# Scales and gate by 32x32 block turns and DMA, logits halves summed from PSUM, fewer passes for bias, logits and b's q/k/v

## What was changed

A head pair's scale stays two columns per tile, in a block padded to 32 columns; VectorE turns the 32x32 blocks, one DMA writes the turned rows to DRAM, another reads them back spread over 64 partitions each. The gate is split in a rounded part and a rest, turned in the same way and placed by four DMAs in SBUF, three rows per head, against three rows of the bias in fp32r, so that the bias product has fp32r operands. The logits take two products per tile, with both halves of the weight side by side in one, and VectorE adds the halves out of PSUM. Attention b's q/k/v becomes three fp32r products with split operands in place of one fp32 product. In attention a the subtraction of the maximum and the normalisation go from VectorE to GpSimd. The slots differ between the two halves, the loops over periods are unrolled, and the second ffn layer's x is held in the place of the first's.

```diff
@@ GpSimd: scale and gate
-                nc.gpsimd.tensor_tensor(scale_w[:, :, :, :], gate[...].to_broadcast([P, NT, 2, FD]),
-                    recip[...].to_broadcast([P, NT, 2, FD]), ALU.mult).then_inc(scale_ready, 1)
+                nc.gpsimd.tensor_tensor(scale[:, :, 0:2], gate[:, :, 2 * p:2 * p + 2],
+                    recip[:, p % 2, :, :].rearrange("p a t -> p t a"), ALU.mult).then_inc(scale_ready, 1)
+            def gate_split(n):
...
+                nc.gpsimd.tensor_copy(gate_parts[:, :, 0:3:2, :], gate[...].to_broadcast([P, NT, 2, FH]))
+                nc.gpsimd.tensor_tensor(gate_parts[:, :, 1, :], gate[:, :, :],
+                    gate_parts[:, :, 0, :].bitcast(fp32), ALU.subtract).then_inc(gate_parts_ready, 1)
+            def a_subtract(m, g):      # was on VectorE
...
+            def a_normalise(m):        # was on VectorE
...
@@ VectorE
+            def scale_turn(n, p):
...
+                nc.vector.transpose(scale_turned[:, p % 2, :], scale[:, :, :].rearrange("p t c -> p (t c)"))
+                if part == 2:          # gate
...
+                    nc.vector.transpose(gate_turned[:, :], gate_parts[...])
+                if name == "logits":
...
+                    nc.vector.reduce_sum(g_sum[:, :, :], parts, AX.X).then_inc(g_sum_ready, 1)
+                    if e == B_XT_LO:
...
+                        nc.vector.tensor_tensor(b_xt_lo[:, :], side[:, :], b_xt_hi[:, :].bitcast(fp32), ALU.subtract)
@@ SyncE
+            def scale_out(n, p):
...
+                for a in range(2):
+                    sp.dma_start(scale_rows[p % 2, a].rearrange("(i c) -> i c", i=QUADRANTS),
+                                 scale_turned[a:P:QUADRANT, p % 2, :]).then_inc(scale_rows_ready, 16)
+            def scale_in(n, p):
+                sp.wait_ge(scale_rows_ready, 32 * (k + 1))
...
+                sp.dma_start(scale_t[:, p % 2, :], bass.AP(src.tensor, src.offset, [[T, 2], [0, FD], [1, T]]))
+            def place_gate(n):
...
+                for i in range(QUADRANTS):
+                    sp.dma_start(gate_t[0:3 * FH, :]..., gate_turned[i * QUADRANT:i * QUADRANT + 3 * FH, :]...)
@@ ScalarE
-                if name == "gate_t":
-                    nc.scalar.activation(gate_t[0:FH, :], misc[0:FH, :], ACT.Copy)
-                if name[:5] == "scale":
-                    nc.scalar.activation(scale_t[:, :], misc[:, :], ACT.Copy)
@@ TensorE
-                        last = split_product(misc[:, t * FH:(t + 1) * FH], tile_of(xt_hi, t), tile_of(xt_lo, t),
-                                             ws_hi[:, :], ws_lo[:, :])
-                if name == "gate_t":
-                        last = nc.tensor.transpose(misc[0:FH, t * P:(t + 1) * P], gate[:, t, :], ident[:, :])
-                if name[:5] == "scale":
-                        last = nc.tensor.transpose(tile_of(misc, t), scale_w[:, t, :, :]..., ident[:, :])
+                        nc.tensor.matmul(dst, tile_of(xt_hi, t), ws_both[...], start=True, stop=False)
+                        last = nc.tensor.matmul(dst[:, 0:FH], tile_of(xt_lo, t), ws_both[:, 0, :],
+                                                start=False, stop=True)
-                nc.tensor.matmul(tile_of(side, t), gate_t[:, t * P:(t + 1) * P], bo[:, :], start=True, stop=False)
+                nc.tensor.matmul(tile_of(side, t), gate_t[:, t * P:(t + 1) * P], bo_rows[:, :], start=True, stop=False)
+                if layer == "b":
+                    split_product(side[:, 0:3 * C], tile_of(b_xt_hi, t), tile_of(b_xt_lo, t), b_w_hi[:, :], b_w_lo[:, :])
@@ slots (first of the two new sets)
-        PV_SLOTS = {3: "3-", 13: "0", 19: "1", 26: "2"}; RECIP_SLOTS = {0: "3-", 7: "0", 17: "1", 22: "2"}
-        OUT_SLOTS = {6: "3-", 17: "0", 19: "1", 30: "2"}
+            pv={4: "3-", 13: "0", 20: "1", 26: "2"}, scale={0: "3-", 9: "0", 16: "1", 23: "2"},
+            turn={4: "3-", 10: "0", 19: "1", 24: "2"}, out={10: "3-", 17: "0", 24: "1", 31: "2"},
@@ every engine
-            with pe.Fori(0, A_LOOP) as k:
+            for k in range(0, A_LOOP):
                 period(a_period(k))
```

More of the change, by code:

```diff
@@ L111, in bass_hybrid_attention_ffn_kernel @@
         probs_t = sb("probs_t", [P, 4, NT, T])
-        recip = sb("recip", [P, 2, NT])
-        scale_w = sb("scale_w", [P, NT, 2, FD])
-        scale_t = sb("scale_t", [P, T])
+        recip = sb("recip", [P, 2, 2, NT])
+        scale = sb("scale", [P, NT, QUADRANT])
+        scale_turned = sb("scale_turned", [P, 2, NT * QUADRANT])
+        scale_t = sb("scale_t", [P, 2, T])
         out_t = sb("out_t", [P, NP, T])
@@ new lines, in bass_hybrid_attention_ffn_kernel @@
+        class Places:
+            misc: dict
+            pv: dict
+            scale: dict
+            out: dict
+            wo: dict
+            wo_add: int
+            gate: tuple
+            marks: tuple
+            turn: dict
+            place_gate: int
+            norm: int
+            rstd: int
+            xn: int
+            store: int
+        FIRST_PLACES = Places(
+            misc={0: "q1", 2: "k1", 5: "v0", 6: "v1", 7: "v2", 8: "v3", 9: "q2", 11: "k2", 15: "q3", 18: "k3", 20: "xt+", 23: "logits+", 24: "q0+", 26: "k0+"},
+            pv={4: "3-", 13: "0", 20: "1", 26: "2"}, scale={0: "3-", 9: "0", 16: "1", 23: "2"}, out={10: "3-", 17: "0", 24: "1", 31: "2"},
+            turn={4: "3-", 10: "0", 19: "1", 24: "2"},
+            wo={13: (0, 1), 15: (2, 3)}, wo_add=15, gate=(3, 8, 11), marks=(3, 8),
+            place_gate=12, norm=14, rstd=14, xn=17, store=18)
@@ new lines, in bass_hybrid_attention_ffn_kernel @@
+        SECOND_PLACES = Places(
+            misc={0: "q1", 3: "k1", 5: "v0", 6: "v1", 7: "v2", 8: "v3", 9: "q2", 11: "k2", 15: "q3", 18: "k3", 20: "xt+", 23: "logits+", 24: "q0+", 26: "k0+"},
+            pv={3: "3-", 13: "0", 21: "1", 27: "2"}, scale={0: "3-", 8: "0", 17: "1", 22: "2"}, out={10: "3-", 18: "0", 23: "1", 31: "2"},
+            turn={2: "3-", 9: "0", 18: "1", 25: "2"},
+            wo={14: (0,), 15: (1, 2), 16: (3,)}, wo_add=16, gate=(2, 6, 11), marks=(3, 8),
+            place_gate=12, norm=13, rstd=12, xn=17, store=12)
@@ L281, in runs @@
+        REST_VALUES, REST_SUMS, REST_RECIP, REST_NORMALISE = (37, 38, 39, 40), (36, 39), 40, 40
+        REST_OT, REST_FC, REST_ADD = 42, 43, 43
+        FIRST_NORM = 14
+        G_SPLIT = 10
+        G_SIDE_RSTD, G_SCORES, G_VALUES = 13, (17, 20, 23, 23), (26, 29, 34, 34)
+        G_SUBTRACT, G_NORMALISE = (25, 28), 36
+        G_REST_VALUES = (34, 36, 36, 36)
+        G_MASKS = (34, 35, 35, 38, 38, 38, 38)
+        TREE_SCORES, TREE_VALUES = (0,), ()
         def runs(phase, task):
@@ L293, in seq_of, with places_of, misc_number @@
             return n, task
-        ORDER = {ph: [t for t in MISC_SLOTS.values() if runs(ph, t)] for ph in ("start", "first", "loop", "last")}
-        ORDER["start"] = ["xt+", "q0+", "k0+", "logits+"]
-        ORDER["tail"] = ["scale3-"]
+        START_MISC = ("xt+", "q0+", "k0+", "logits+")
         START_BANK = {"xt": misc, "q0": turned[0], "k0": turned[1], "logits": misc}
[L301 to L312, removed]
+        def places_of(n):
+            return FIRST_PLACES if n < B - 1 else SECOND_PLACES
+        MISC_ORDER = [(-1, task) for task in START_MISC]
+        for n in range(PERIODS):
+            MISC_ORDER += [(n, task) for _, task in sorted(places_of(n).misc.items())
+                           if not (n == LAST and task[-1] == "+")]
+        MISC_ORDER += [(PERIODS, "scale3-")]
+        def misc_number(n, task):
+            return MISC_ORDER.index((n, task))
         def misc_read(n, task):
@@ L320, in misc_read, with misc_before @@
                 return v_ready, s * NT + (int(name[1]) + 1)
-            if name[:5] == "scale":
[L322 to L332, removed]
+            return {"xt": xt_lo_ready, "logits": g_sum_ready}[name], s + 1
+        def misc_before(n, task):
+            at = misc_number(n, task)
+            return misc_read(*MISC_ORDER[at - 1]) if at else None
         OWN_SCORES, OWN_VALUES = (0, 2), (3,)
@@ L451, in side_read @@
                 return b_qt_ready, m + 1
+            if task == "xt" and layer == "b":
+                return b_xt_lo_ready, m + 1
             return {"xt": s_xt_ready, "ot": s_ot_ready}[task], side_seq(layer, m) + 1
@@ L481, in side_qkv_of, with halved_at, summed_view @@
             return s_qkv_odd if isinstance(m, int) and m == 1 else s_qkv
+        raw_b_w = out_t[:, NP - 1, 0:3 * C]
+        HALVED = [(0, t) for t in sorted(TREE_SCORES)] + [(1, t) for t in sorted(TREE_VALUES)]
+        def halved_at(m, kind, t):
+            if m < A_AHEAD or (kind, t) not in HALVED:
+                return None
+            return (m - A_AHEAD) * len(HALVED) + HALVED.index((kind, t))
+        def summed_view(prod, kind):
+            return prod.rearrange("p (h t d) -> p h t d", h=AH, t=AH) if kind == 0 else \
+                prod.rearrange("p (h d t) -> p h d t", h=AH, d=AD)
         def a_scores_product(engine, q_src, k_src, dst):
```

(167 more changed lines are left out.)

302 lines of the change are left out of this document (185 added, 117 removed).

## The program it belongs to

```python
# x: (8, 512, 128) f32
x = x + attn_a(layernorm(x))   # per token: 16 heads of 8, softmax over the 16 heads, @ Wfc.T
x = x + ffn(layernorm(x))
x = x + attn_b(layernorm(x))   # causal linear attention in buckets of 64, 16 heads of 8
x = x + ffn(layernorm(x))

def ffn(x):                    # 8 heads of 64, T = 512, gate keeps the 3 best heads
    s = sigmoid(x @ Ws);  scores = s where s is among the top 3 of its 8, else 0
    attn = softmax(q @ k.T / 8);  out = attn @ v              # per head, 512 x 512
    proj = out @ Wo + bo                                      # per head
    return sum over heads of proj * scores
```

## The kernel as it stood

| | before |
|---|---|
| time, median of 3 | 1200.48 us |
| profiled execution, its own time | 1200.29 us |
| its span | 1198.6 us |
| granted TensorE clock, mean | 0.98 |
| TensorE busy | 1110.6 us (93%) |
| ScalarE busy | 850.5 us (71%) |
| VectorE busy | 843.9 us (70%) |
| GpSimd busy | 445.5 us (37%) |
| chain that ended last | TensorE 73%, VectorE 15%, issue 5%, ScalarE 4% |

### Profiler output for the unedited kernel

How to read it: one execution, slowest core, us unless ns; L and a number is a source line. 1 busy time by engine, 2 the same in 40 slices (tenths; PEclk the granted TensorE clock), 3 DMA queues, 4 the chain that set the end, 5 groups by cost and what they waited for, 6 DMA issues and landing times.

```text
span 1198.6 us, 21078 instructions
## 1 busy us (share of the span) xinstructions
PE 1110.6 (93%) x6568; PEld 781.5 (65%) x6568; DVE 843.9 (70%) x1647; ACT 850.5 (71%) x2018; POOL 445.5 (37%) x280
## 2 busy tenths in 40 slices
PE   3368899998989989899999999999999999999998
PEld 2245576675756657576677767677776767767665
DVE  7896978969698796975656666565666656565543
ACT  4166777867776786778778687877868787686774
POOL 7784838559384774930202121030211103021100
PEclk8589999999999999999999999999999999999999
DMA  4023322323323323332332333233243233234340
GB/s 123 0 63 71 88 66 68 88 48 83 88 55 76 83 59 76 88 73 60 89 71 61 88 88 70 70 88 73 67 96 88 63 77 88 66 76 97 89 98 9
DMA packets 56597, 88.85 MB, mean 74 GB/s; under 512 B 8552, under 2 KB 15216, under 8 KB 56560
## 3 DMA queue, kind: packets, MB, share of 16 engines
q1 hardware_dynamic: 56560, 88.38, 31.3%
HBM read 3.68 MB, written 2.10 MB: 5 GB/s over the span
## 4 chain that ended last, share of the span: by engine, by line
PE 73%; DVE 15%; issue 5%; ACT 4%; POOL 1%; DVEq 0%; DMA 0%; ACTq 0%; POOLq 0%
PE heads_out L1469 17%; PE turned L1454 14%; PE scores L1446 8%; PE scores L1447 7%; PE side L1482 4%; DVE neg_max L1029 4%; DVE a_s L1081 4%; PE misc L1391 3%; PE misc L1393 3%; PE misc L1392 3%; PE side L1505 3%; DVE s_o L1115 2%; ACT probs L778 2%; PE misc L1418 2%; PE side L1493 1%
## 5 line engine op out<-in xcount | busy, mean ns | idle before, releaser
L1029 DVE TENSOR_REDUCE neg_max<-scores 128x1 f32<-128x512 f32 x512 | 344.0, 681 | 139.1 <-PE scores L1447 139.0
L778 ACT ACTIVATE probs<-scores,neg_max 128x512 f32<-128x512 f32 x512 | 356.6, 697 | 65.1 <-DVE neg_max L1029 63.9
L784 ACT ACTIVATE probs_t<-turned 128x512 f32<-128x512 f32 x512 | 308.2, 602 | 91.4 <-PE turned L1454 89.7
L1454 PE MATMUL turned<-ident,probs 128*128 128x128 f32 x2048 | 311.8, 275 | 27.5 <-ACT probs L778 26.4
L1454 PEld LDWEIGHTS turned<-ident,probs 128*128 128x128 f32 x2048 | 246.9, 141 | 97.2 <-ACT probs L778 50.5
L628 POOL TENSOR_TENSOR scale_w<-gate,recip 128x512 f32<-128x512 f32 x63 | 66.0, 1047 | 542.7 <-DVE recip L1034 422.5
L1446 PE MATMUL scores<-k_lo,q_rows 128*128 128x512 f32 x512 | 257.6, 503 | 1.7 <-DMA k_twice<-k_hi 1.1
L1469 PE MATMUL heads_out<-probs_t,v_sb 128*64 128x512 f32 x1008 | 230.2, 598 | 0.0
L1447 PE MATMUL scores<-k_twice,q_rows 128*128 128x512 f32 x512 | 202.6, 396 | 0.0
L1469 PEld LDWEIGHTS heads_out<-probs_t,v_sb 128*64 128x64 f32 x1008 | 66.8, 136 | 117.7 <-issue 115.8
L1446 PEld LDWEIGHTS scores<-k_lo,q_rows 128*128 128x128 f32 x512 | 97.2, 190 | 64.1 <-issue 55.6
(11 more groups left out here) (194 smaller groups left out, 1516.0 us busy)
## 6 DMA issues: line engine op xcount, KB each, us to landing
q_rows<-q_hi SPq DMA_DIRECT2D x126, 256.0 KB, 3.8
k_twice<-k_hi SPq DMA_DIRECT2D x252, 128.0 KB, 2.8
q_rows<-q_lo SPq DMA_DIRECT2D x126, 128.0 KB, 3.7
out_dram<-x_all SPq DMA_DIRECT2D x7, 256.0 KB, 2.4
x_all<-in_L_attn_a_x_dram SPq DMA_DIRECT2D x2, 256.0 KB, 2.9
probs_t<-in_L_ffn_Wkv_dram SPq DMA_DIRECT2D x1, 512.0 KB
probs_t<-in_L_ffn_Wq_dram SPq DMA_DIRECT2D x1, 256.0 KB
wo<-in_L_ffn_Wo_dram SPq DMA_DIRECT2D x1, 256.0 KB
```

What stands on the lines that cost most here:

```text
L778: nc.scalar.activation(probs[:, u % 4, :], scores[u % 3][:, :], ACT.Exp, bias=neg_max[:, u:u + 1], accum_out=row_sum[:, u:u + 1]).then_inc ...
L784: nc.scalar.activation(probs_t[:, h % 4, :, t * P:(t + 1) * P], turned[u % 2][:, :].rearrange("p (c q) -> p c q", c=NT), ACT.Copy)\
L1029: nc.vector.tensor_reduce(neg_max[:, u:u + 1], scores[u % 3][:, :], AX.X, ALU.max, negate=True)\
L1454: last = nc.tensor.transpose(tile_of(turned[u % 2], c), probs[:, u % 4, c * P:(c + 1) * P], ident[:, :])
```

## A guess before measuring

TensorE was taken to bound the b-periods, with VectorE's lumps holding it up in a-periods. Savings of 26 us in eight b-periods, 14 in seven a-periods and 2 in the first sum to 42 us: 1158 us, range 1142 to 1178.

## On the chip

Slower: a run takes 3.7% more time than it did.

The changed kernel takes 1244.66 us (median of 4 runs, 1243.42 to 1246.9) against 1200.6 us for the kernel before on the same chip: a ratio of 1.0369, 95% interval 1.0356 to 1.0381. It is slower by 44 us. The profiled execution took 1245.75 us, its span is 1244.0 us.

The account below looks back on a forecast made before the run.

Parts of the forecast that it names:

- TensorE is the limit in the b-periods, and about 3.3 us a period leave it: Second half: TensorE is busy 71.57 of 72 us; about 3.3 us saved in each of eight b-periods, 26 us.
- the row of 0.39 us for a bias product: TensorE: a bias product drops from 0.39 us to about 0.25 us, a single short pass; four save 0.56 us.
- Two DMAs at 2.8 us each, with five or six units between turn and use, hide: Scale path: two successive DMAs, 2.8 us each, should hide behind five or six units of over 2 us.
- The rival: SyncE's in-order queue delays q/k rows or scales: 0.9 us at 64 pairs, 58 us lost, about 1216 us; slower 0.07.
- the 42 us gained: Whole kernel: summed saving of 26 us in b-periods, 14 us in a-periods and about 2 us in the first period.
- About 2 us gained in an a-period: a-periods, where VectorE's lumps (59.40 us) stay and hold up TensorE: about 2 us saved in each of seven, 14 us.
- 1158 us: Whole kernel: the predicted time, range 1142 to 1178 us; faster 0.91, within 0.2% 0.02, slower 0.07.

## Afterwards

### Why the prediction was wrong

The cause of the 44 us is the DMA that spreads a pair's two rows of scales over 128 partitions. Its source had an outermost dimension of 2, and while it ran the 16 DMA engines were 0.13 busy in the mean, as much as two of them: 51 GB/s, some 7 us from issue until VectorE could use it. With the same read cut into two DMAs of 64 rows each, and nothing else changed, the kernel took 1187.3 us in place of 1244.7, faster than the kernel before (1200.3). A constant SBUF tile or distinct DRAM rows as the source, both with 128 rows outermost, gave 1187.3 and 1186.9 us. The Trainium skill, DMA: Bandwidth & Descriptors, Rules for kernel authors, states the rule: an outermost dimension of a size c under 16, such as a leading broadcast, "confines the whole DMA to at most c engines". The trace agrees: a mean busy share of 0.13 of the 16 while the slow read ran.

Point by point:

- *TensorE is the limit in the b-periods, and about 3.3 us a period leave it.* Right. Without the scale DMAs and the gate's placements a b-period took 67.17 us against 70.19, and TensorE's busy time fell by 3.2 us. One term was misread: the row of 0.39 us for a bias product spans two overlapping passes, which took 0.23 us from their start to the next product's, against 0.15 us for the single pass after: 0.3 us for four bias products and not 0.56.
- *Two DMAs at 2.8 us each, with five or six units between turn and use, hide.* This is the step that failed. The row taken for the price was a transfer of 128 KB between SBUF rows with 64 partitions outermost; the shape of the new source was not looked at. From the issue of the write (two DMAs of 2 KB) at 917.75 to VectorE's start at 927.76 it was 10.0 us in place of 5.6, 7 of them the read. And the count began late: the scale was turned by 910.9, but SyncE's in-order queue held the gate's four issues (3.40 us) and eight q and k issues in front of it. SyncE's list also has the write one unit behind the turn and the read two units behind, so of the five units of this pair three were left for the read. VectorE then stood up to 5.0 us at the scaling of the output, with the next maximum and the q remainder behind it.
- *The rival: SyncE's order delays q and k rows, or scales land late, 0.9 us a pair, 58 us lost against 42 gained, 1216 us.* The right mechanism, with too small a chance. Lateness fell on 24 of 63 pairs, mean 2.8 us (67.9 us). With VectorE's wait taken out and all DMAs left in, the time fell by 58 us, to 1186.4: the rival's price, which was luck, as no row gave the 0.9 us. What it had wrong is the 42 us gained: without that wait the kernel was only 14 us faster than before. The DMAs cost another 18 us (1186.4 against 1168.1 without the scale DMAs and the gate's placements), and the a-periods gave some 9 us less than counted.
- *The gate's placement was not priced.* Its four issues hold SyncE for 3.4 us in each period. With them taken out and the scales still slow the kernel took 1210.9 us, and TensorE waited 1.7 us for k rows over the run where it had been 15.6. So the placements make the lateness worse, but without them the kernel was still 10 us slower than before.
- *About 2 us gained in an a-period.* Too much: 0.7 us without these DMAs (71.63 to 70.90). VectorE's sums of the attention stand in front of a maximum there and hold TensorE for 2.59 us at one place of each such period, where its longest wait before was 1.07 us. With each of these waits came a stretch at a granted clock of 0.50, the 1.2 GHz level, where the kernel before stayed at 1.00. Some 2.5 us of work at half clock cost about 1.3 us, an estimate from 421.5 to 424.0 us of that run; this fits TensorE's busy time, down by 1.7 us there and by 3.2 in a b-period. No run takes this wait out. The a-periods account for most of the difference between 1158 us and the 1168.1 us that the kernel took without the scale DMAs and the gate's placements: 1.3 us too much in seven periods is 9 us.

### What to carry to other kernels

Before a DMA takes over an engine's work, look at the outermost dimension of both its sides: a broadcast that leads with two rows moved 256 KB at 51 GB/s here, the pace of two engines, and the same rows as two DMAs of 64 partitions landed in 2.9 us. Price a new transfer from a row of the same shape, and add the queue in front of it, which is all that the issuing engine has in its list between the producer and this issue. A run that replaces a slow source should change one property at a time, since two of the runs here would have fitted the wrong explanation.

### What the runs showed of the hardware

- A read of 256 KB whose source is 2 rows outermost ran at a flat 51 GB/s, 5 us, with the DMA engines 0.13 busy in the mean. In two DMAs with 64 rows outermost it went at up to 205 GB/s. Reading the same 2 KB row of DRAM 64 times did not slow it: these landed in 2.9 us, where a read of 128 distinct rows landed in 2.8.
- TensorE, held for 2.67 us by the missing operand, came back at a granted clock of 0.50 from 929.7 to 932.4 us, so that stall cost about 1.3 us more than its own length, an estimate (half of the 2.7 us). The length of the wait alone does not decide it: of the changed kernel's eight waits for the q remainder, those of 2.45, 2.67 (twice), 3.12 and 3.70 us had a clock of 0.50 at their end or within about 1 us, and those of 2.24, 2.30 and 2.70 us did not. With the read cut in two, a wait of 3.71 us for k rows left the clock at 1.00.
- The four small placements of the gate, 12 KB each, take SyncE 3.4 us to issue, 0.85 us each; the 256 KB of scales take 0.55.
